# A table stage with its loads spread, its last transfers on two queues, and its rows scaled by minus two

## The chip, the cores and the metric

The kernel runs on one core of one Trainium2 chip. The metric is the device time of one execution in microseconds. The core has five engines that run their own instruction streams and wait for each other by semaphores: TensorE (PE; its weight loads are shown as PEld), VectorE (DVE), ScalarE (ACT), GpSimd (POOL) and SyncE (SP), which here only issues transfers. Sixteen DMA engines move data between the device memory, the on-chip SBUF and the PSUM banks.

## The reference, cut to what matters

Inputs are `x` (32 batches of 256 rows of 256 numbers) and a context `ctx` (32 batches of 77 rows of 256). Every batch is aligned by dynamic time warping: distances between the context rows and the normalised rows of `x`, a table of costs, a path back through it, and the context rows added to the rows of `x` along the path. A mixture of experts follows.

```python
def _layernorm(x, axis=-1, eps=1e-05):
    m = jnp.mean(x, axis=axis, keepdims=True)
    v = jnp.var(x, axis=axis, keepdims=True)
    return (x - m) / jnp.sqrt(v + eps)
...
            aa = jnp.sum(a * a, axis=-1)[:, None]
            bb = jnp.sum(b * b, axis=-1)[None, :]
            ab = a @ b.T
            return jnp.sqrt(jnp.maximum(aa + bb - 2.0 * ab, 0.0))
...
                    r = d_ij + jnp.minimum(jnp.minimum(up, left), diag)
...
    x = x + _L0_xattn_ref(ctx_1024, _layernorm(x, axis=-1))
    x = x + _L0_ffn_ref(_layernorm(x, axis=-1), L0_ffn_Wr, L0_ffn_br, ...)
```

Here `a` is the context and `b` the normalised rows. The feed-forward part picks one of 8 experts a row by a router, normalises, and multiplies by that expert's two matrices.

## The kernel before, in words

The program has three large parts: (1) the distances of all 32 batches, (2) the cost table, the path and the weights' conversion, (3) the routing, a sort of the rows by expert, and the experts' products tile by tile. The change lies in the first part and where it passes to the second.

**The batch pipeline.** Every engine runs the function `pipeline`: a list of pairs (lag, stage); in step s it runs each stage for batch s minus its lag, in the order of the list. All 32 steps are written out. Sets of buffers are 4 for inputs and distances, 2 for the normalised rows and the banks. A batch goes as follows.

- SP loads `x` (line 301) and `ctx` (304). `x` of batch b + 4 is asked for once batch b has been normalised (`reload_x`).
- VectorE takes the statistics (`statistics`, line 735; `moments`, 742), adds EPS (`variance`, 747), ScalarE takes the root (`deviations`, 553), VectorE inverts it and refines it by one Newton step (752 to 768), stores a product for the router (`take_spread`, 772) and normalises the 256 rows (`normalise`, 802).
- ScalarE squares the normalised rows and the context rows and sums them (`squares`, 563 and 564).
- TensorE turns context and rows (`turn`, 1188 and 1194), ScalarE copies both to SBUF (`read_turned`, 570 and 572), and TensorE multiplies them (`products`, 1206). The eight rows 96 to 103 of the same product are the router's logits. A second bank takes the row norms, spread over 77 partitions by a product with the identity (1210), and the context's logits (1213).
- ScalarE adds the context norms to the row norms (`sum_norms`, 579). VectorE forms minus two times the product plus these (`square_dist`, 811), bounds it below (`guard`, 817), and makes a guess of the inverse root from its bits in two operations (824, 829). ScalarE takes the root and squares it (594, 599); GpSimd corrects the root by the residue (`residue`, 485 and 488; `finish_dist`, 494). For the last three batches (LATE) VectorE does this after its pipeline.
- TensorE turns the logit rows of the distances back (`turn_logits`, 1221), ScalarE keeps them (587).

**From the distances to the table.** Each distance tile has 77 rows and 4 segments of 64 columns. Batches 0 to 25 are stored to device memory (line 323), and read back as rows of the cost table in two groups, batches 0 to 15 and 16 to 25, with four loads a group, one for each segment (`load_cost`, 341). The four loads of a group stand together in SP's queue, behind the store of batch 17 and of batch 27. Batches 26 to 31 go directly from the distance tile to the table, with four transfers a batch (328). VectorE begins the table (line 856 on) when all of these have landed.

**Around it.** At the start GpSimd clears buffers and makes constants (442 to 468); its longest piece fills the cost table (468). TensorE begins when all constants are made and the small inputs have landed (1177). ScalarE's queue also loads the experts' first matrices, one every four batches (546), and behind its pipeline ScalarE squares them (608). SP loads the second matrices after the last direct transfer (293).

## Time and profile before

| | |
|---|---|
| median of 3 runs | 865.75 us (865.59 to 865.95) |
| the profiled execution | 864.1 us |
| its span, first to last instruction | 862.3 us |
| mean granted TensorE clock | 0.889 |
| busy: PE, DVE, ACT, POOL | 662.3, 637.9, 444.2, 283.3 us |
| first and last L1206 group | 15.82 and 138.75 us |
| VectorE's first instruction of the table part | 164.07 us |

The span is counted from the first instruction; all positions in the text are us from there. A row of a timeline gives the start, the length, the engine, the line in the program, the operation with what it writes and reads, how many were merged, and in brackets how long the engine was idle before it and what ended that. SPq and ACTq are transfers as their queues issue them; their length is that of the issue. Instructions of one engine overlap, so the distance from start to start tells the cost of one better than its length. A granted clock of 1.00 is 2.4 GHz, 0.50 is 1.2 GHz.

### The profile page before, as it was taken

The numbers are of one execution on the slowest core, as the hardware profiler recorded it, in microseconds if no ns is written. First come the engines' busy times: TensorE is split into PE (matmuls) and PEld (weight loads), VectorE is DVE, ScalarE is ACT, GpSimd is POOL, SyncE is SP. The second block draws the span as 40 slices with busy tenths as digits, with TensorE's granted clock in tenths as the row PEclk, the third lists the DMA queues.
The fourth block names the chain that finished last, engine by engine and source line by source line (L and its number), as shares of the span: only waits on it lengthen the run. The fifth ranks groups of instructions, "written<-read, shape, count | busy, mean of one in ns | idle before, by whom it ended". The sixth has DMA issues, their size and how long they took to land.

```text
span 862.3 us, 18713 instructions
## 1 busy us (share of the span) xinstructions
PE 662.3 (77%) x5073; PEld 546.3 (63%) x5074; DVE 637.9 (74%) x1969; ACT 444.2 (52%) x1057; POOL 283.3 (33%) x434
## 2 busy tenths in 40 slices
PE   3767774007886567750599999999999999999993
PEld 2656553003332266540498988898898989989883
DVE  7999867399998879884467777777777777777762
ACT  3888759446787534431344444444444444444440
POOL 5466644156640005777012222222222222222111
PEclk9999958557999777775699999999999999999997
DMA  4657762751022063785301111111111111111100
GB/s 157 188 166 212 174 157 44 141 181 17 16 75 75 0 189 111 244 269 188 110 26 32 52 50 50 49 49 42 48 30 48 49 49 50 51 51 51 29 10 1
DMA packets 74265, 76.10 MB, mean 88 GB/s; under 512 B 25896, under 2 KB 67821, under 8 KB 73966
## 3 DMA queue, kind: packets, MB, share of 16 engines
q1 hardware_dynamic: 65078, 49.90, 21.8%
q0 software_dynamic: 6944, 17.01, 5.6%
q10 hardware_dynamic: 2176, 8.39, 3.2%
q8 instruction: 31, 0.51, 0.3%
q14 instruction: 36, 0.29, 0.1%
HBM read 52.16 MB, written 23.22 MB: 87 GB/s over the span
## 4 chain that ended last, share of the span: by engine, by line
PE 53%; DVE 21%; POOL 10%; issue 6%; DMA 4%; ACT 2%; SPq 2%; DVEq 0%; POOLq 0%; ACTq 0%
PE bank L1322 8%; PE bank L1323 8%; PE bank L1324 8%; PE bank L1340 8%; PE bank L1341 8%; PE bank L1339 8%; POOL sorted_rows L524 7%; DVE work L956 4%; DVE work L880 3%; DMA w_mem<-in_x 3%; POOL work L507 2%; PE bank L1306 2%; PE bank L1206 1%; SPq L328 1%; DVE w_mem L802 1%
## 5 line engine op out<-in xcount | busy, mean ns | idle before, releaser
L720 ACT ACTIVATE work<-bank,b_s,relu_scale 128x256 f32<-128x256 f32 x312 | 159.0, 560 | 202.3 <-PE bank L1324 199.4
L533 POOL DMA_INDIRECT out<-work x78 | 86.5, 1109 | 355.0 <-DVE work L1162 334.3
L1322 PE MATMUL bank<-work,w_mem 128*128 128x256 f16 x624 | 170.9, 274 | 1.1 <-DVE work L1135 1.1
L1323 PE MATMUL bank<-work,w_mem 128*128 128x256 f16 x624 | 170.9, 274 | 0.0
L1324 PE MATMUL bank<-work,w_mem 128*128 128x256 f16 x624 | 170.8, 274 | 0.0
L1341 PE MATMUL bank<-w_mem 128*128 x624 | 170.2, 273 | 0.0
L1340 PE MATMUL bank<-w_mem 128*128 x624 | 170.2, 273 | 0.0
L1339 PE MATMUL bank<-w_mem 128*128 x624 | 170.1, 273 | 0.0
L1145 DVE CAST w_mem<-work 128x512 f16<-128x512 f32 x156 | 66.4, 426 | 116.6 <-ACT work L720 115.2
L1147 DVE TENSOR_TENSOR w_mem<-work,w_mem 128x512 f16<-128x512 f32 x156 | 108.0, 692 | 5.4
L1240 PE MATMUL bank<-w_mem,diag 128*128 128x512 f32 x128 | 70.6, 635 | 20.2 <-ACT w_mem L627 10.1
L524 POOL DMA_INDIRECT sorted_rows<-work x48 | 47.1, 981 | 78.4 <-DVE work L1072 64.1
L1322 PEld LDWEIGHTS bank<-work,w_mem 128*128 x624 | 61.3, 98 | 8.9 <-issue 1.5
L1324 PEld LDWEIGHTS bank<-work,w_mem 128*128 x624 | 61.3, 98 | 7.3
L1323 PEld LDWEIGHTS bank<-work,w_mem 128*128 x624 | 61.3, 98 | 7.2
L1340 PEld LDWEIGHTS bank<-w_mem 128*128 128x128 f16 x624 | 61.0, 98 | 7.1
L1339 PEld LDWEIGHTS bank<-w_mem 128*128 128x128 f16 x624 | 61.0, 98 | 7.1
L1341 PEld LDWEIGHTS bank<-w_mem 128*128 128x128 f16 x624 | 61.0, 98 | 7.1
L709 ACT ACTIVATE work<-bank,b_s,g_s 128x256 f32<-128x256 f32 x78 | 39.8, 560 | 49.0 <-PE bank L1306 49.0
L1206 PE MATMUL bank<-w_mem 128*104 128x256 f32 x128 | 39.6, 438 | 29.6 <-ACT w_mem L572 29.6
L1240 PEld LDWEIGHTS bank<-w_mem,diag 128*128 128x128 f32 x128 | 24.6, 202 | 48.3 <-issue 40.9
L1268 PE MATMUL bank<-b_all,work 128*128 128x256 f32 x128 | 43.1, 500 | 14.3 <-DMA b_all<-in_ctx 8.1
(218 smaller groups left out, 1298.1 us busy)
## 6 DMA issues: line engine op xcount, KB each, us to landing
work<-sorted_rows SPq DMA_DIRECT2D x39, 260.0 KB, 2.7
w_mem<-in_x SPq DMA_DIRECT2D x32, 256.0 KB, 3.4
w_mem<-in_L_ffn_W ACTq DMA_DIRECT2D x8, 1024.0 KB, 7.0
w_mem<-in_L_ffn_W SPq DMA_DIRECT2D x8, 1024.0 KB, 9.1
work<-in_x SPq DMA_DIRECT2D x6, 1024.0 KB, 7.0
w_mem<-in_ctx SPq DMA_DIRECT2D x32, 77.0 KB
b_all<-in_ctx SPq DMA_DIRECT2D x8, 308.0 KB
sorted_rows<-pad_rows SPq DMA_DIRECT2D x9, 260.0 KB, 3.6
```

The lines of the kernel that those rows point to most:

```text
L524: gp.indirect_dma_start(sorted_dram, bass.IndirectOffsetOnAxis(ap=slot[:, g % SETS, t:t + 1], axis=0), rows[g % SETS][:, t, :], None).then ...
L533: gp.indirect_dma_start(out_rows, bass.IndirectOffsetOnAxis(ap=tile_in[:, q, t, C_ID:C_ID + 1].bitcast(I32), axis=0), y_o[:, q % OUTS, t, ...
L720: last = sc.activation(h_f[:, j, (c % 2) * TR:(c % 2 + 1) * TR], bank[1 + j][:, (c % 2) * TR:(c % 2 + 1) * TR], ACT.Relu, bias=b1_s[:, bas ...
L1145: ve.tensor_copy(hi, h_f[:, j, :]).then_inc(sig["h_hi_ready"], 1)
L1147: ve.tensor_tensor(lo, h_f[:, j, :], hi, ALU.subtract).then_inc(sig["hs_ready"], 1)
L1240: te.matmul(LOW[j][:, :], diag[:, n % 2, :], mem_f[:, at + j * 512:at + (j + 1) * 512], start=True, stop=False)
L1322: te.matmul(to, hi, x_hi[:, u, d, :], start=(d == 0), stop=False)
L1323: te.matmul(to, hi, x_lo[:, u, d, :], start=False, stop=False)
L1324: last = te.matmul(to, lo, x_hi[:, u, d, :], start=False, stop=(d == KD - 1))
L1339: te.matmul(to, h_hi[:, u, c, ts], hi, start=(c == 0 and t == 0), stop=False)
L1340: te.matmul(to, h_hi[:, u, c, ts], lo, start=False, stop=False)
L1341: last = te.matmul(to, h_lo[:, u, c, ts], hi, start=False, stop=(c == KF - 1 and t == TT - 1))
```

## The change

- The four table loads of a group are issued one per batch, behind the stores of four consecutive batches, instead of together.
- Of the direct transfers of batches 28 to 31 (SHARED), two of four are issued by ScalarE after its pipeline.
- Four clears and the block of ones move from GpSimd to VectorE's start; the buffer `norms` and its clear are gone. TensorE waits for the ones and the identity alone, and ScalarE for the clears at its first root, behind its first weight load.
- EPS is the bias of ScalarE's root. The Newton step is arranged anew and yields minus two times the inverse deviation; rows are normalised with it, so the product is already minus two times the one needed. The row norm, which was a sum of squares on ScalarE, follows from the same factor in two small VectorE operations (`norm_square`, `norm`). TensorE adds it in the product's own bank.
- `square_dist` adds the context norm and bounds in one operation, without the eight logit rows, which ScalarE copies apart (`keep_rows`). The guess of the inverse root takes one operation on the bits.
- `take_spread` becomes two operations over all batches behind the loop.

The core of the diff:

```diff
+        def store_direct(eng, b, q, k):
+            eng.dma_start(cost[32 * QUAD[k] + b:32 * QUAD[k] + b + 1, 1 + LAG * k:1 + LAG * k + T, 1:SW + 1],
+                          dist[0:T, q, k, 1:SW + 1]).then_inc(sig[f"direct_stored{q}"], 16)
...
-                    for k in range(SEG):
...
+                    for k in range(SEG if b < SHARED else SEG // 2):
+                        store_direct(sp, b, q, k)
...
-                    if b == min(last + 1, B - 1):
-                        load_cost(first, last)
...
+                    if last + 1 <= b < last + 1 + SEG:
+                        load_cost(first, last, b - last - 1)
+            def load_cost(first, last, k):
...
-                for k in range(SEG):
...
+                if k == 0:
...
+                sp.dma_start(cost[32 * QUAD[k] + first:32 * QUAD[k] + last, 1 + LAG * k:1 + LAG * k + T, :].rearrange("p t j -> p (t j)"),
+                             dist_dram[first:last, k:k + 1, :, :].rearrange("b k t j -> b (k t j)")).then_inc(sig["cost_loaded"], 16)
...
-            gp.memset(c_t, 0.0).then_inc(sig["a_cleared"], 1)
-            gp.memset(norms, 0.0).then_inc(sig["a_cleared"], 1)
-            gp.memset(c_logits[:, :, :], 0.0).then_inc(sig["a_cleared"], 1)
-            gp.memset(dist, BIG).then_inc(sig["a_cleared"], 1)
             gp.memset(cost, BIG).then_inc(sig["cost_filled"], 1)
...
-                sc.activation(dev[:, q, :], mv[:, q, :, 1], ACT.Sqrt).then_inc(sig["dev_ready"], 1)
+                if i * AR + q == 0:
+                    act.wait_ge(sig["a_cleared"], 4)
+                act.wait_ge(sig["moments_ready"], i * AR + q + 1)
+                sc.activation(dev[:, q, :], mv[:, i * AR + q, :, 1], ACT.Sqrt, bias=eps_t[:, :]).then_inc(sig["dev_ready"], 1)
...
-                act.wait_ge(sig["xn_ready"], b + 1)
-                for t in range(2):
-                    sc.activation(junk_x[:, u, t, :], xn[:, u, t, :], ACT.Square, accum_out=xx[:, u, t:t + 1])
                 sc.activation(junk_c[:, u, :], cg[:, q, :], ACT.Square, accum_out=cc[:, q, :]).then_inc(sig["sq_ready"], 1)
...
+            def keep_rows(i, q):
                 b, u = i * AR + q, q % 2
...
                 act.wait_ge(sig["dist_done"], b + 1)
-                sc.activation(norms[0:T, u, :], bank[6 + u][0:T, 0:S], ACT.Identity, bias=cc[:, q, :]).then_inc(sig["norms_ready"], 1)
-                sc.activation(c_logits[0:T, bass.ds(b, 1), :].rearrange("p b e -> p (b e)"), bank[6 + u][0:T, S:S + E], ACT.Copy)\
+                sc.activation(l_rows[:, q, :], bank[4 + u][W0:TW, 0:S], ACT.Copy).then_inc(sig["l_rows_ready"], 1)
...
-            act.wait_ge(sig["a_cleared"], 4)
...
+            act.wait_ge(sig["tables_made"], 1)
+            for b in range(SHARED, B):
+                act.wait_ge(sig["dist_ready"], b + 1)
+                for k in range(SEG // 2, SEG):
+                    store_direct(act, b, b % AR, k)
...
+            ve.memset(ones_f[:, :], 1.0).then_inc(sig["ones_made"], 1)
+            ve.memset(c_t, 0.0).then_inc(sig["a_cleared"], 1)
+            ve.memset(eps_t[:, :], EPS).then_inc(sig["a_cleared"], 1)
+            ve.memset(c_logits[:, :, :], 0.0).then_inc(sig["a_cleared"], 1)
+            ve.memset(dist, BIG).then_inc(sig["a_cleared"], 1)
...
-            def variance(i, q):
-                dve.wait_ge(sig["moments_ready"], i * AR + q + 1)
-                ve.tensor_scalar(mv[:, q, :, 1], mv[:, q, :, 1], EPS, None, ALU.add).then_inc(sig["var_ready"], 1)
...
+            def newton_product(i, q):
+                dve.wait_ge(sig["newton_chain"], (i * AR + q) * 3 + 1)
+                ve.scalar_tensor_tensor(out=newton[:, q, :], in0=mv[:, i * AR + q, :, 1], scalar=EPS, in1=rstd[:, q, :], op0=ALU.add, op1=ALU.mult)\
+                    .then_inc(sig["newton_chain"], 1)
...
-                dve.wait_ge(sig["newton_chain"], (i * AR + q) * 4 + 4)
-                ve.tensor_tensor(rstd[:, q, :], rstd[:, q, :], newton[:, q, :], ALU.mult).then_inc(sig["rstd_ready"], 1)
...
-            def take_spread(i, q):
-                dve.wait_ge(sig["rstd_ready"], i * AR + q + 1)
-                ve.scalar_tensor_tensor(out=spread[:, bass.ds((i * AR + q) * AT, AT)], in0=rstd[:, q, :], scalar=-0.5, in1=mv[:, q, :, 1],
-                                        op0=ALU.mult, op1=ALU.mult).then_inc(sig["spread_ready"], 1)
...
+                dve.wait_ge(sig["newton_chain"], (i * AR + q) * 3 + 3)
+                ve.scalar_tensor_tensor(out=rstd_2[:, i * AR + q, :], in0=newton[:, q, :], scalar=-3.0, in1=rstd[:, q, :], op0=ALU.add, op1=ALU.mult)\
+                    .then_inc(sig["rstd_ready"], 1)
...
+            def norm_square(i, q):
+                b = i * AR + q
+                after(dve, sig["dist_done"], b - 3)
+                dve.wait_ge(sig["rstd_ready"], b + 1)
+                ve.tensor_tensor(xx[:, q, :], rstd_2[:, b, :], rstd_2[:, b, :], ALU.mult).then_inc(sig["xx_squared"], 1)
+            def norm(i, q):
+                b = i * AR + q
+                dve.wait_ge(sig["xx_squared"], b + 1)
+                ve.tensor_scalar(xx[:, q, :], xx[:, q, :], -0.25 * D * EPS, float(D), ALU.mult, ALU.add).then_inc(sig["xx_ready"], 1)
...
-                ve.scalar_tensor_tensor(out=d2[:, r, :], in0=bank[4 + u][0:TW, 0:S], scalar=-2.0, in1=norms[:, u, :],
-                                        op0=ALU.mult, op1=ALU.add).then_inc(sig["d2_raw"], 1)
...
+                dve.wait_ge(sig["sq_ready"], b + 1)
+                dve.wait_ge(sig["l_rows_ready"], b + 1)
+                ve.tensor_scalar(d2[:, r, :], bank[4 + u][0:T, 0:S], cc[:, q, :], TINY, ALU.add, ALU.max).then_inc(sig["d2_ready"], 1)
...
+            def inverse_root(i, q):
...
+                ve.tensor_scalar(rsq[:, r, :].bitcast(I32), d2[:, r, :].bitcast(I32), -0.5, float(0x5F3759DF - (1 << 23)), ALU.mult, ALU.add)\
                     .then_inc(sig["rsq_ready"], 1)
...
+            pipeline(dve, B, AR, [(2, invert), (5, square_dist), (2, newton_product), (1, moments), (2, newton_square),
+                                  (5, inverse_root), (2, newton_apply), (0, statistics),
+                                  (2, normalise), (2, norm_square), (2, centre_router), (2, small_terms), (2, norm)], peel=B // AR)
+            link(ve.scalar_tensor_tensor(out=spread[:, :], in0=mv.rearrange("p b t m -> p (b t) m")[:, :, 1], scalar=EPS, in1=rstd_2.rearrange("p b t -> p (b t)"),
+                                         op0=ALU.add, op1=ALU.mult))
+            ve.tensor_scalar(spread[:, :], spread[:, :], 0.25, None, ALU.mult).then_inc(sig["spread_ready"], 1)
...
-            pe.wait_ge(sig["const_made"], N_CONST)
...
+            pe.wait_ge(sig["ones_made"], 1)
...
-                pe.wait_ge(sig["sq_ready"], b + 1)
-                for t in range(2):
-                    te.matmul(bank[6 + u][0:T, t * P:(t + 1) * P], xx[:, u, t:t + 1].to_broadcast([P, T]), ident[:, :], start=True, stop=True)
+                pe.wait_ge(sig["xx_ready"], b + 1)
+                for t in range(AT):
+                    te.matmul(bank[4 + u][0:T, t * P:(t + 1) * P], xx[:, q, t:t + 1].to_broadcast([P, T]), ident[:, :], start=False, stop=True,
+                              skip_group_check=True)
...
+                pe.wait_ge(sig["l_rows_ready"], b + 1)
                 for t in range(AT):
-                    last = te.transpose(bank[2 + u][:, S + t * TW:S + (t + 1) * TW], d2[:, r, t * P:(t + 1) * P], ident[0:TW, 0:TW])
+                    last = te.transpose(bank[2 + u][:, S + t * E:S + (t + 1) * E], l_rows[:, q, t * P:(t + 1) * P], ident[0:E, 0:E])
```

How the order of the instructions moves is shown at three places. First VectorE, from one inversion to the normalised rows and the norm, one step in the middle of the pipeline; `w_mem` holds all buffers of this stage, `bank` is PSUM. Before:

```order
L752 RECIPROCAL w_mem<-w_mem 128x2
L811 SCALAR_TENSOR_TENSOR w_mem<-bank,w_mem 104x256
L756 TENSOR_TENSOR w_mem<-w_mem 128x2
L742 BN_AGGR w_mem<-w_mem 128x2 x2
L817 TENSOR_SCALAR w_mem<-w_mem 77x256
L760 TENSOR_TENSOR w_mem<-w_mem 128x2
L747 TENSOR_SCALAR w_mem<-w_mem 128x2
L824 TENSOR_SCALAR w_mem<-w_mem 77x256
L764 TENSOR_SCALAR w_mem<-w_mem 128x2
L772 SCALAR_TENSOR_TENSOR spread<-w_mem 128x2
L829 TENSOR_SCALAR w_mem<-w_mem 77x256
L768 TENSOR_TENSOR w_mem<-w_mem 128x2
```

The same step of VectorE after the change, with the statistics and the normalisation behind it (L735 and L802 before, L740 and L807 now):

```order
L752 RECIPROCAL w_mem<-w_mem 128x2
L815 TENSOR_SCALAR w_mem<-bank,w_mem 77x256
L756 SCALAR_TENSOR_TENSOR w_mem<-w_mem 128x2
L746 BN_AGGR w_mem<-w_mem 128x2 x2
L761 TENSOR_TENSOR w_mem<-w_mem 128x2
L821 TENSOR_SCALAR w_mem<-w_mem 77x256
L766 SCALAR_TENSOR_TENSOR w_mem<-w_mem 128x2
L740 BN_STATS w_mem<-w_mem 128x6 x2
L807 TENSOR_SCALAR w_mem<-w_mem 128x256 x2
L773 TENSOR_TENSOR w_mem<-w_mem 128x2
L779 TENSOR_SCALAR w_mem<-w_mem 128x2
```

Of the twelve rows ahead of the statistics seven are left, and two small ones (L773, L779) follow the normalisation.

Second SP's queue at the end of the pipeline; `dist_rows` is the device memory of the distances, `work` holds the cost table, 1x77x64 is a direct transfer and 10x5005 a table load. Before:

```order
L304 DMA w_mem<-in_ctx 77x256
L323 DMA dist_rows<-w_mem 77x4x65 x4
L328 DMA work<-w_mem 1x77x64 x8
L341 DMA work<-dist_rows 10x5005 x4
L328 DMA work<-w_mem 1x77x64 x16
L293 DMA w_mem<-in_L_ffn_W 128x8x256 x6
```

The same end of SP's queue after the change (the pair of one table load and two direct transfers stands four times):

```order
L309 DMA w_mem<-in_ctx 77x256
L328 DMA dist_rows<-w_mem 77x4x65 x4
L286 DMA work<-w_mem 1x77x64 x8
L345 DMA work<-dist_rows 10x5005
L286 DMA work<-w_mem 1x77x64 x2
...
L298 DMA w_mem<-in_L_ffn_W 128x8x256 x6
```

The four loads are apart now, and 8 of the 16 transfers behind them have left the queue.

Third ScalarE behind its pipeline: the last root, logits and square, and the squares of the weights. Before:

```order
L599 ACTIVATE w_mem<-w_mem 77x256
L594 ACTIVATE w_mem<-w_mem 77x256
L587 ACTIVATE x_logits<-bank 128x16
L599 ACTIVATE w_mem<-w_mem 77x256
L608 ACTIVATE w_mem,ssq<-w_mem 128x2048 x8
L612 ACTIVATE w_bound<-bank 128x8
```

The same place of ScalarE after the change:

```order
L589 ACTIVATE w_mem<-w_mem 77x256
L583 ACTIVATE x_logits<-bank 128x16
L594 ACTIVATE w_mem<-w_mem 77x256
L286 DMA work<-w_mem 1x77x64 x8
L602 ACTIVATE w_mem,ssq<-w_mem 128x2048 x8
L606 ACTIVATE w_bound<-bank 128x8
```

The eight direct transfers (L286) stand ahead of the squares of the weights (L608 before, L602 now).

## Rows read from the trace of the kernel before

**Rows 1.** The chain that ended last, 90 to 170 us: start, us, what

```profile
101.72 13.06 DMA w_mem<-in_x
...
138.75 1.08 PE bank L1206 x4
...
157.79 5.86 DMA work<-w_mem
...
164.07 1.12 DVE work L856
```

**Rows 2.** Timeline of PE, L1206: start, us, engine line op, [idle before <-releaser]

```profile
15.82 2.00 PE L1206 MATMUL bank<-w_mem 128*104 128x256 f32 x4 [0.90 <-ACT w_mem L572]
...
26.63 1.08 PE L1206 MATMUL bank<-w_mem 128*104 128x256 f32 x4 [0.60 <-ACT w_mem L572]
...
29.77 1.08 PE L1206 MATMUL bank<-w_mem 128*104 128x256 f32 x4 [0.60 <-ACT w_mem L572]
...
103.45 1.48 PE L1206 MATMUL bank<-w_mem 128*104 128x256 f32 x4 [1.58 <-ACT w_mem L572]
...
129.01 1.08 PE L1206 MATMUL bank<-w_mem 128*104 128x256 f32 x4 [0.60 <-ACT w_mem L572]
```

**Rows 3.** Busy time by stretch: us, PE, PEld, DVE, ACT, POOL, PEclk, DMA share, GB/s

```profile
70.00:90.00 20.00, 14.64 (x116) 12.39 (x114) 20.00 (x90) 17.57 (x78) 14.27 (x18) 1.00 0.71 218
...
110.00:130.00 20.00, 15.21 (x65) 12.37 (x66) 12.47 (x60) 10.74 (x48) 8.29 (x11) 0.55 0.64 158
...
150.00:160.00 10.00, 0.33 (x2) 0.36 (x2) 0.00 (x0) 9.40 (x10) 0.00 (x0) 0.50 0.73 48
```

**Rows 4.** Timeline of DVE, one step of the loop

```profile
77.85 0.74 DVE L735 BATCH_NORM_STATS2 w_mem<-w_mem 128x6 f32<-128x256 f32 x2
...
79.92 0.25 DVE L817 TENSOR_SCALAR w_mem<-w_mem 77x256 f32<-77x256 f32 x1
80.10 0.14 DVE L760 TENSOR_TENSOR w_mem<-w_mem 128x2 f32<-128x2 f32 x1
80.17 0.15 DVE L747 TENSOR_SCALAR w_mem<-w_mem 128x2 f32<-128x2 f32 x1
80.28 0.29 DVE L824 TENSOR_SCALAR w_mem<-w_mem 77x256 int32<-77x256 int32 x1
...
80.63 0.28 DVE L829 TENSOR_SCALAR w_mem<-w_mem 77x256 int32<-77x256 int32 x1
...
80.90 0.74 DVE L735 BATCH_NORM_STATS2 w_mem<-w_mem 128x6 f32<-128x256 f32 x2
```

**Rows 5.** Timeline of ACT, the squares of the rows

```profile
86.07 0.42 ACT L563 ACTIVATE w_mem<-w_mem 128x256 f32<-128x256 f32 x1
...
86.89 0.40 ACT L564 ACTIVATE w_mem<-w_mem 77x256 f32<-77x256 f32 x1
```

**Rows 6.** Waits of DVE, 0 to 170 us: engine, line <- waited for: us, times, longest

```profile
DVE w_mem L735 <- DMA w_mem<-in_x: 13.4, 5, 5.7
```

**Rows 7.** The loads of x, line L301: from issue to landing

```profile
DMA to landing us min/median/max: 2.6/3.4/13.1
```

**Rows 8.** Timeline of all engines, the first 16 us

```profile
4.71 6.29 DVE L747 TENSOR_SCALAR w_mem<-w_mem 128x2 f32<-128x2 f32 x1
...
6.33 4.64 POOL L468 MEMSET work<- 128x5460 f32 x1
...
12.61 0.99 PE L1177 MATMUL bank<-wr,ones_f 128*128 128x8 f32 x4 [12.61 <-DMA br<-in_L_ffn_br]
...
12.89 0.72 DVE L802 TENSOR_SCALAR w_mem<-w_mem 128x256 f32<-128x256 f32 x2
```

**Rows 9.** Timeline of SP, the direct transfers

```profile
136.95 6.79 SPq L328 DMA_DIRECT2D work<-w_mem  x8
...
145.44 13.13 SPq L328 DMA_DIRECT2D work<-w_mem  x16
```

**Rows 10.** Timeline of ACT, the squares of the weights

```profile
183.19 1.91 ACT L608 ACTIVATE w_mem<-w_mem 128x2048 f32<-128x2048 f32 x1 [22.74 <-DMA w_mem<-in_L_ffn_W]
```

More of the change, by code:

```diff
@@ L54 @@
 GROUPS = ((0, 16), (16, 26))
+SHARED = 28
 DIRECT = GROUPS[-1][1]
@@ L326, in store_dist @@
                         sp.wait_ge(sig["tables_made"], 1)
-                    for k in range(SEG):
-                        sp.dma_start(cost[32 * QUAD[k] + b:32 * QUAD[k] + b + 1, 1 + LAG * k:1 + LAG * k + T, 1:SW + 1],
-                                     dist[0:T, q, k, 1:SW + 1]).then_inc(sig[f"direct_stored{q}"], 16)
+                    for k in range(SEG if b < SHARED else SEG // 2):
+                        store_direct(sp, b, q, k)
                 for first, last in GROUPS:
-                    if b == min(last + 1, B - 1):
-                        load_cost(first, last)
-            def load_cost(first, last):
-                if first == 0:
+                    if last + 1 <= b < last + 1 + SEG:
+                        load_cost(first, last, b - last - 1)
+            def load_cost(first, last, k):
+                if first == 0 and k == 0:
                     sp.wait_ge(sig["tables_made"], 1)
-                for r in range(AR):
-                    sp.wait_ge(sig[f"dist_stored{r}"], 16 * len(range(r, last, AR)))
-                for k in range(SEG):
-                    sp.dma_start(cost[32 * QUAD[k] + first:32 * QUAD[k] + last, 1 + LAG * k:1 + LAG * k + T, :].rearrange("p t j -> p (t j)"),
-                                 dist_dram[first:last, k:k + 1, :, :].rearrange("b k t j -> b (k t j)")).then_inc(sig["cost_loaded"], 16)
+                if k == 0:
+                    for r in range(AR):
+                        sp.wait_ge(sig[f"dist_stored{r}"], 16 * len(range(r, last, AR)))
+                sp.dma_start(cost[32 * QUAD[k] + first:32 * QUAD[k] + last, 1 + LAG * k:1 + LAG * k + T, :].rearrange("p t j -> p (t j)"),
+                             dist_dram[first:last, k:k + 1, :, :].rearrange("b k t j -> b (k t j)")).then_inc(sig["cost_loaded"], 16)
             for u in range(AR):
@@ L442, in _ @@
             link(gp.memset(ident[:, :], 0.0))
+            gp.affine_select(out=ident[:, :], in_=ident[:, :], compare_op=ALU.not_equal, fill=1.0, base=0,
+                             pattern=[[-1, P]], channel_multiplier=1).then_inc(sig["ident_made"], 1)
             link(gp.memset(tri[:, :], 1.0))
@@ L455, in _ @@
             gp.iota(pad_rows[:, C_ID:C_ID + 1].bitcast(I32), [[0, 1]], base=NTOK, channel_multiplier=0).then_inc(sig["const_made"], 1)
-            gp.affine_select(out=ident[:, :], in_=ident[:, :], compare_op=ALU.not_equal, fill=1.0, base=0,
-                             pattern=[[-1, P]], channel_multiplier=1).then_inc(sig["const_made"], 1)
             gp.affine_select(out=minus_h[:, :], in_=minus_h[:, :], compare_op=ALU.not_equal, fill=-1.0, base=0,
@@ L798, in normalise @@
                 after(dve, sig["xt_done"], b - 1)
-                after(dve, sig["sq_ready"], b - 1)
                 dve.wait_ge(sig["rstd_ready"], b + 1)
                 for t in range(AT):
-                    last = ve.tensor_scalar(xn[:, u, t, :], xg[:, q, t, :], mv[:, q, t, 0:1], rstd[:, q, t:t + 1], ALU.subtract, ALU.mult)
+                    last = ve.tensor_scalar(xn[:, u, t, :], xg[:, q, t, :], mv[:, b, t, 0:1], rstd_2[:, b, t:t + 1], ALU.subtract, ALU.mult)
                 last.then_inc(sig["xn_ready"], 1)
@@ L1198, in products @@
                 b, u = i * AR + q, q % 2
-                after(pe, sig["d2_raw"], b - 1)
+                after(pe, sig["d2_ready"], b - 1)
                 after(pe, sig["c_logits_kept"], b - 1)
```

76 lines of the change are left out of this document (24 added, 52 removed).

## The prediction

> **What bounds the kernel now.** I read the chain of waits first, for the stretch in which the changed lines run [rows 1]. The reader sees three kinds of link there. A load of x lasts 13.06 us from 101.72 on. The last first product (L1206) of the batch pipeline starts at 138.75. Then a queue of small transfers follows, whose last one is issued at 157.79 and lands 5.86 later, and only then, at 164.07, does VectorE begin the table. So three pieces of time can change: up to the first L1206 at 15.82 [rows 2], the 122.9 us from there to the last at 138.75, and the 25.3 us from there to 164.07. What follows 164.07 does the same work in the same order, and I move it unchanged.
>
> Next the timeline of TensorE [rows 2], for the pace. There are 32 L1206 groups, one a batch, each ended by a wait for ScalarE's copy L572. The shortest distance is 3.14 (26.63 to 29.77), with 0.60 of waiting: that is a round of TensorE's products and transposes, ScalarE's copy, and back. From 29.77 to 103.45, 20 batches, the mean is 3.68. From 103.45 to 129.01 four batches take 25.6. The stretches [rows 3] say why. In 70 to 90 VectorE is busy 20.00 of 20 us, ScalarE 17.57, GpSimd 14.27: VectorE sets the pace. In 110 to 130 no engine is full, the granted clock is 0.55 (1.08 becomes 2.00 for the same four matmuls, as in the first of rows 2), and the 13.06 us load stands just before. VectorE waited for x 13.4 us in all, five times, 5.7 at the most [rows 6].
>
> **The change, part by part.** The sum is made against the profiled execution, 864.1 us (span 862.3).
>
> *The step on VectorE.* An undisturbed step lasts 3.05 (77.85 to 80.90) [rows 4]. By the distances from start to start L817 is 0.18, L747 0.11, and L824, L764 and L772 together 0.35. These five go: 0.64. Two operations on two columns come (the norm from the squared factor); their nearest row is L760, 0.07, and the second waits at once for the first, for which I add 0.08: 0.22. L811 stays one pass from the PSUM over 256 columns, and is left as it was. The spread becomes two operations after the loop, off the path. New floor: 3.05 - 0.64 + 0.22 = 2.63. Above its floor the step was held up by 3.68 - 3.05 = 0.63 on the mean. If all of this stays, 3.26; if the hold-ups shrink with the operations, TensorE's round of 3.14 sets the pace. I take 3.2.
>
> *The step on ScalarE.* Two squares of rows go: 86.07 to 86.89, 0.82 [rows 5]. At 17.57 of 20 busy and 3.68 a batch its step was 3.2, and becomes 2.4. The copy of the eight logit rows takes the place of L579 with the same 256 columns, at nothing. ScalarE also no longer waits for the normalised rows ahead of its copy. That gain is in the pace already; 2.4 lies under 3.14. TensorE's transposes of 8 instead of 104 rows lie in the 0.60 that it waits anyway.
>
> *The table loads.* Before, four of them stand in SP's queue ahead of a load of x; now one a batch. The pace of 25.6 us for four batches against 4 x 3.14 = 12.6 shows what this burst costs, stall and low clock together: 13.0. Each of four batches now has one load of a quarter ahead of its x. I keep 3.5 for stalls and clock in the whole stage: about a quarter of 13.0. Bounds: 0 and 13.
>
> *First batch interval.* The first three take 26.63 - 15.82 = 10.81; less 2 x 3.14 the first, on the low clock, was 4.5; I keep it. Middle piece: 4.5 + 30 x 3.2 + 3.5 = 104.0 instead of 122.9: -18.9.
>
> *The start.* VectorE's L747 was held from 4.71 for 6.29 us, until GpSimd's fill of the cost table (6.33 + 4.64) was through [rows 8]. L747 is gone, and four clears ahead of that fill go to VectorE, where x is still under way. From 4.71 to 6.33 the clears that now leave held it, 1.6 us at least; I take 2, as the first was running already, so the fill ends near 9. If the normalisation L802 is held until then, it starts near 9.6 instead of 12.89, and the first product 2.9 later as before, at 12.5: -3.3. A second condition is the small loads: TensorE waited for them until 12.61. The weight load on ScalarE's queue, which ran beside them, is now issued from the start, so I expect them near 10. Bounds: 0, if they still land at 12.6, and -5. VectorE's clears cost nothing as long as they end before x arrives; if they are held like L747, the start gains 1 less.
>
> The Trainium skill, "SBUF — State Buffer", section "Who interferes with whom", says that a VectorE operation with two SBUF inputs is held only by a GpSimd operation that reads SBUF, and one in a 2-port mode by any. By this rule the fill, which only writes, holds L802 but not the two-input steps ahead of it, and the start is the 12.5 above; by the plain reading of the row (everything is held) it would be 0.8 later. L747, a one-input operation, being held by the fill agrees with the rule; no row shows a two-input one beside it.
>
> *The direct transfers.* SP issues 8 from 136.95, then the four table loads, and 16 from 145.44 in 13.13 us, 0.82 each [rows 9]. Of these 16, ScalarE's queue now takes 8, and the table loads stand between the others. By issue alone SP ends 8 x 0.82 = 6.6 us earlier. The last landing of 5.86 shows that the queue behind was full as well: in 150 to 160 the DMA share is 0.73 for only 48 GB/s, beside 218 GB/s at 0.71 in 70 to 90 [rows 3]. These are the table loads of ten rows, and they must still all be moved. I take -5.0, between 0 (engines bound) and -10 (the backlog goes too).
>
> On ScalarE the eight transfers wait for the last distances, and eight squares of the weights are queued behind them. At the latest these start when SP's last transfer is issued, 157.79 - 5 = 152.8, and last 8 x 1.91 = 15.3 and a little more. Who waits for them? The next squares, and those waited 22.74 us for their own load, until 183.19 [rows 10], which moves with the end to 178. About 10 us of cover are left, so the cost is nothing; without that cover it would be up to 5.
>
> Sum: -3.3 - 18.9 - 5.0 = -27.2, so 864.1 becomes 836.9. The median of the three runs lies 1.65 above the profiled one: 838.5.
>
> **The rivals.** *VectorE and GpSimd still hold each other up.* For it: mean 3.68 against a floor of 3.05. If a step stays at 3.55, 30 x 0.35 = 10.5 come back: 849. Against it: VectorE would have 0.9 us of slack in each.
>
> *The end is bound by the DMA engines.* Then the second queue gives nothing: +5.0, 843.5. For it: the share of 0.73 at 48 GB/s. Against it: SP issues from 136.95 to 158.6 almost without a pause, 24 times 0.82. The Trainium skill, "DMA: Bandwidth & Descriptors", section "Issuing engines are not separate DMA queues", states this rival as a rule: a second issuing engine saves only the issue time, which is usually small beside the transfer. Here the rows show 19.9 us of issue, which is not small; by the rule the time would be the 843.5, by the issue row 837.
>
> *The table loads do not become harmless.* Spread, they delay four loads of x instead of two, and the stall and the low clock stay: 13.0 instead of 3.5, and the clock takes some batches more, say 9 us: 857. For it: the loads move the same bytes in the same ring as x.
>
> *Slower: x is late in every batch.* A buffer of x is asked for when its batch is normalised, and read two steps later, less the statistics and normalisation of that step (0.67 + 0.72): with 3.14 there are 4.9 us for a load that takes 3.4 in the median [rows 7]. A faster pace asks for more at once: 218 GB/s at 3.68 would be 255. If the mean load grows over 6.0 (2 x 3.68 - 1.4), the pace is that of before; at 8 it is 4.7 a batch: 31 x 4.7 = 145.7 in place of 104, 838.5 + 41.7 = 880. For it: the 13.06. Against it: DMA was 0.71 busy at 218 GB/s, so 255 would be 0.83, still under full.
>
> **How the numbers follow.** My forecast has 0.58; VectorE held up 0.14; the end bound by DMA 0.13; table loads 0.10; slower 0.05. The forecast's own range is 830 to 847. With the best bounds together (start -5, pace 3.14, end -8) it would be 829. At the other end I go to 854, past the held-up case, which leaves about half of the table-load case and the slower one out. Faster by more than 0.2%, which is what a measurement of this kernel can tell: 0.94, as all cases but the last are. Within: 0.02. Slower: 0.04.
>
> **What would show it.** In the profile of the changed kernel: first L1206 near 12.5 (later than 15: the start was wrong); distances of 3.1 to 3.3 through the middle, with VectorE under 90% busy (3.5 and 100%: the first rival); no wait for x over 2 us, clock at 1.00 around the batches that follow the table loads; last L1206 near 116 to 117 and VectorE's table start some 20 us behind it (25: the end was bound by DMA); ScalarE's second group of squares still waiting for its load; and 698 us from the table's start to the end. A different figure in this last piece would make the forecast wrong at its base.

## The result, and the profile after

The changed kernel takes 862.67 us in the median of nine runs (859.61 to 864.21), the kernel before 867.11 on the same chip (865.3 to 869.32): a ratio of 0.994, with a 95% interval of 0.9923 to 0.9956. It is faster, by 4 us where 27 were forecast. Its profiled execution lasted 862.98 us, with a span of 861.1.

The chain of waits (start, us, what) has the three marks of [rows 1]:

```profile
98.47 7.85 DMA w_mem<-in_x
...
108.72 6.70 DMA w_mem<-in_x
...
116.86 9.21 DMA w_mem<-in_x
...
139.22 1.08 PE bank L1200 x4
...
150.89 10.01 DMA work<-w_mem
...
161.31 1.12 DVE work L851
```

Three loads of x now stand in the chain instead of the one of 13.06. The last first product (L1200, which was L1206) comes at 139.22, not earlier than the 138.75 of before. The table starts at 161.31, 2.8 us earlier.

| stretch, us | before | forecast | after |
|---|---|---|---|
| up to the first product | 15.8 | 12.5 | 14.4 |
| first to last product | 122.9 | 104.0 | 124.8 |
| last product to the table | 25.3 | 20.3 | 22.1 |
| table to the end | 698.2 | 698.2 | 699.8 |

**The start.** The timeline (start, us, engine, line, idle before and its releaser):

```profile
10.05 0.72 DVE L807 TENSOR_SCALAR w_mem<-w_mem 128x256 f32<-128x256 f32 x2
...
11.35 0.99 PE L1170 MATMUL bank<-wr,ones_f 128*128 128x8 f32 x4 [11.35 <-DMA br<-in_L_ffn_br]
...
14.44 1.15 PE L1200 MATMUL bank<-w_mem 128*104 128x256 f32 x2 [0.78 <-ACT w_mem L569]
```

The normalisation moved from 12.89 [rows 8] to 10.05, but TensorE still waits for the small load br, the router's bias.

**The step.** TensorE's first products, deep in the stage, and one step of VectorE beside GpSimd:

```profile
84.53 1.08 PE L1200 MATMUL bank<-w_mem 128*104 128x256 f32 x4 [0.56 <-ACT w_mem L569]
88.40 1.08 PE L1200 MATMUL bank<-w_mem 128*104 128x256 f32 x4 [0.56 <-ACT w_mem L569]
```

```profile
71.31 0.15 DVE L773 TENSOR_TENSOR w_mem<-w_mem 128x2 f32<-128x2 f32 x1
71.49 0.59 DVE L779 TENSOR_SCALAR w_mem<-w_mem 128x2 f32<-128x2 f32 x1
71.99 0.15 DVE L752 RECIPROCAL w_mem<-w_mem 128x2 f32<-128x2 f32 x1
...
72.45 0.50 DVE L756 SCALAR_TENSOR_TENSOR w_mem<-w_mem 128x2 f32<-128x2 f32 x1
...
73.03 0.12 DVE L761 TENSOR_TENSOR w_mem<-w_mem 128x2 f32<-128x2 f32 x1
...
73.28 0.68 DVE L766 SCALAR_TENSOR_TENSOR w_mem<-w_mem 128x2 f32<-128x2 f32 x1
```

```profile
71.32 0.73 POOL L482 TENSOR_TENSOR w_mem<-w_mem 77x256 f32<-77x256 f32 x1 [1.25 <-ACT w_mem L594]
72.19 0.73 POOL L485 TENSOR_TENSOR w_mem<-w_mem 77x256 f32<-77x256 f32 x1
73.07 0.86 POOL L493 TENSOR_TENSOR w_mem<-w_mem 77x256 f32<-77x256 f32 x1
```

The distance is 3.87, and from 57.48 to 103.85 there are twelve steps of it. In the step of VectorE and GpSimd, add start and duration on both engines. L779 ends at 72.08 and GpSimd's L482 at 72.05; L756 ends at 72.95 and L485 at 72.92; L766 ends at 73.96 and L493 at 73.93. Three operations on two columns each last until a GpSimd operation is through: together 1.77, where L773, L752 and L761 beside them take 0.12 to 0.15. That is some 1.3 us of a step. The step shown is no exception: from 50 to 98 us these three lines start 37 times, each time while a GpSimd operation is under way, and each time they end 0.01 to 0.04 behind it.

The busy times by stretch, to set beside [rows 3] (us, PE, PEld, DVE, ACT, POOL, granted clock, DMA share, GB/s):

```profile
70.00:90.00 20.00, 14.56 (x109) 11.76 (x108) 19.83 (x74) 14.20 (x54) 11.70 (x16) 1.00 0.60 184
110.00:130.00 20.00, 14.25 (x80) 11.35 (x80) 14.50 (x57) 11.11 (x42) 8.82 (x12) 0.83 0.80 169
150.00:160.00 10.00, 0.00 (x0) 0.00 (x0) 0.00 (x0) 9.08 (x9) 0.00 (x0) 0.50 0.56 48
```

VectorE executes 74 operations in 70 to 90 instead of 90, and is as full as before: 19.83 of 20. ScalarE and GpSimd are busy for less: 14.20 and 11.70 instead of 17.57 and 14.27.

### The profile page after: what moved, and what is told of

It is laid out like the page before. It is cut to its first block, busy times and chain, and to the rows that moved or that the text cites. A ratio compares the mean times of both kernels' runs of the same rounds, so it can differ in the third digit from the quotient of the medians.

```text
span 861.1 us, 18396 instructions
## 1 busy us (share of the span) xinstructions
PE 668.5 (78%) x5073; PEld 549.0 (64%) x5074; DVE 634.8 (74%) x1880; ACT 428.7 (50%) x929; POOL 279.0 (32%) x429
## 4 chain that ended last, share of the span: by engine, by line
PE 53%; DVE 23%; POOL 9%; issue 6%; DMA 6%; SPq 1%; ACT 1%; DVEq 0%; POOLq 0%; ACTq 0%
PE bank L1317 8%; PE bank L1318 8%; PE bank L1319 8%; PE bank L1336 8%; PE bank L1335 8%; PE bank L1334 8%; POOL sorted_rows L523 7%; DVE work L951 4%; DVE work L875 3%; DMA w_mem<-in_x 3%; POOL work L506 2%; DVE w_mem L807 2%; PE bank L1301 2%; DVE w_mem L740 1%; DMA work<-w_mem 1%
## 5 line engine op out<-in xcount | busy, mean ns | idle before, releaser
L1335 PEld LDWEIGHTS bank<-w_mem 128*128 128x128 f16 x624 | 61.1, 98 | 7.1
L1334 PEld LDWEIGHTS bank<-w_mem 128*128 128x128 f16 x624 | 61.1, 98 | 7.1
L1336 PEld LDWEIGHTS bank<-w_mem 128*128 128x128 f16 x624 | 61.1, 98 | 7.0
L1263 PE MATMUL bank<-b_all,work 128*128 128x256 f32 x128 | 47.0, 536 | 11.3 <-DMA b_all<-in_ctx 5.2
L1200 PE MATMUL bank<-w_mem 128*104 128x256 f32 x128 | 38.3, 426 | 18.6 <-ACT w_mem L569 18.6
```

Source lines behind the costliest of these rows:

```text
L1334: te.matmul(to, h_hi[:, u, c, ts], hi, start=(c == 0 and t == 0), stop=False)
L1335: te.matmul(to, h_hi[:, u, c, ts], lo, start=False, stop=False)
L1336: last = te.matmul(to, h_lo[:, u, c, ts], hi, start=False, stop=(c == KF - 1 and t == TT - 1))
```

## The experiments

**One GpSimd operation a batch.**

```
 residue:
-    gp.tensor_tensor(corr, d2, root2, subtract)
-    gp.tensor_tensor(corr, corr, rsq, mult)
 finish_dist:
-    gp.tensor_tensor(dist, corr, root, add)
+    gp.tensor_tensor(dist, root2, root, add)
```

> Of the three GpSimd operations on a batch only the last one, the addition that writes the distances, is left; the subtraction and the multiplication of the root's correction are left out, so the distances are the uncorrected ones. VectorE's own instructions are unchanged. Theory A (VectorE's small operations are held by GpSimd's): of the three holds in a step of the changed kernel (0.59, 0.50 and 0.68 where such an operation takes about 0.07) two go, about 0.95 us, so VectorE's step of 3.86 falls below the 3.14 of the early batches and the pace is 3.1 to 3.3. Theory B (VectorE's step is that long by its own chain of write and wait): the pace stays 3.86. By A the 20 steps up to 103.85 shorten by 12 to 14 us and the time is near 850; by B it stays at 863.

This kernel leaves out the correction of the root, so its distances are the uncorrected ones; it is there for the time alone. Measured: 855.69 us, one run. TensorE's timeline in the same part of the stage:

```profile
72.92 1.08 PE L1198 MATMUL bank<-w_mem 128*104 128x256 f32 x4 [0.56 <-ACT w_mem L567]
76.05 1.08 PE L1198 MATMUL bank<-w_mem 128*104 128x256 f32 x4 [0.56 <-ACT w_mem L567]
79.19 1.08 PE L1198 MATMUL bank<-w_mem 128*104 128x256 f32 x4 [0.56 <-ACT w_mem L567]
```

The pace is 3.14, although VectorE's work was not touched: theory A. The time fell by less than A said. The faster stage waits for x in its middle (steps of 5.01 and 4.80 between 53.69 and 63.50), and x comes late near its end as before: the last seven steps take 35.6.

**The small tiles in PSUM.**

```
-    rstd = area(AR, AT)
+    rstd = bank[6][:, 0:AR * AT]          # PSUM
+    xx_raw = bank[6][:, 32:32 + AR * AT]
-    tensor_tensor(xx, rstd_2, rstd_2, mult)
-    tensor_scalar(xx, xx, -0.25 * D * EPS, D, mult, add)
+    tensor_tensor(xx_raw, rstd_2, rstd, mult)
+    tensor_scalar(xx, xx_raw, 0.5 * D * EPS, D, mult, add)
     # the context's logits move from bank 6 + u to bank 4 + u
```

> The reciprocal (rstd) and the square for the norm now lie in a PSUM bank that only VectorE uses; GpSimd still does its three operations, and VectorE executes the same number of instructions. The small operations thereby read at most one operand from SBUF. Theory A (small operations with two SBUF inputs, or in a two-port mode, are held by GpSimd's reading of SBUF): the three holds go, and the pace is 3.1 to 3.4 instead of 3.86, the time 848 to 855. Theory B (VectorE's own chain): 3.86 or a little more, time 863 to 866. Theory C (the hold only moves on to the long SBUF operations, the normalisation and the inverse root): the small ones are short, but those two grow by as much as the others lost; pace 3.6 to 3.9, time 858 to 863.

Measured: 855.96 us, ratio 0.9875 (0.9839 to 0.991), clear of the changed kernel's 0.994 (0.9923 to 0.9956) and 1 us above theory A's range. VectorE and GpSimd in two steps of it:

```profile
78.66 0.94 DVE L808 TENSOR_SCALAR w_mem<-w_mem 128x256 f32<-128x256 f32 x1
79.52 0.15 DVE L774 TENSOR_TENSOR bank<-w_mem,bank 128x2 f32<-128x2 f32 x1
79.71 0.16 DVE L780 TENSOR_SCALAR w_mem<-bank 128x2 f32<-128x2 f32 x1
...
84.57 0.14 DVE L757 SCALAR_TENSOR_TENSOR w_mem<-w_mem,bank 128x2 f32<-128x2 f32 x1
...
85.04 0.14 DVE L767 SCALAR_TENSOR_TENSOR w_mem<-w_mem,bank 128x2 f32<-128x2 f32 x1
```

```profile
78.73 0.72 POOL L486 TENSOR_TENSOR w_mem<-w_mem 77x256 f32<-77x256 f32 x1
79.59 0.72 POOL L494 TENSOR_TENSOR w_mem<-w_mem 77x256 f32<-77x256 f32 x1
...
84.15 0.72 POOL L483 TENSOR_TENSOR w_mem<-w_mem 77x256 f32<-77x256 f32 x1 [0.69 <-ACT w_mem L595]
85.02 0.72 POOL L486 TENSOR_TENSOR w_mem<-w_mem 77x256 f32<-77x256 f32 x1
```

L780 (L779 before) runs in the middle of GpSimd's L494, 79.59 to 80.31, and takes 0.16 instead of 0.59. L757 (L756) and L767 (L766) run inside L483 and L486 and take 0.14 each instead of 0.50 and 0.68. From 18 to 100 us these three start 24 times with at least 0.2 us of a GpSimd operation still to come, and take 0.14 to 0.16 each time. Part of theory C is seen too: the normalisation L808, from SBUF to SBUF, lasts 0.94 beside L486 instead of some 0.4. But there is room for that now. 21 of the 31 steps are 3.14, and VectorE is busy 61.1 us of the 70 from 20 to 90 (68.5 in the changed kernel). So the hold by GpSimd made the pace of 3.86; moving operands to another place ended it, with their sizes and the number of operations unchanged.

The Trainium skill, "SBUF — State Buffer", section "Who interferes with whom", says that a VectorE operation with two SBUF inputs contends with a GpSimd operation that reads SBUF, and one in a 2-port mode, which a tensor_scalar can enter, with any; that whichever is issued first holds the shared ports for its whole length while the other waits; and that an operation with at most one SBUF input outside those modes does not contend. The traces agree: L756 and L766 (two inputs, 0.50 and 0.68) and L779 (a tensor_scalar, 0.59) are held, and L757, L767 and L780 with an operand in PSUM (0.14, 0.14, 0.16) are not.

**All direct transfers on SP.**

```
-SHARED = 28
+SHARED = B
```

> All the direct transfers are issued by SP again, none by ScalarE; the rest is the changed kernel's. Theory i (the end is bound by issuing, 0.82 us each): the eight that ScalarE took come back into SP's row, 6.6 us, and the stretch from the last first product to VectorE's table start grows from 22.1 to 28 or 29, the time to 869. Theory ii (the end is bound by the DMA engines, which work off table loads in packets of 20,020 bytes, ten of them on ten engines): the last landing stays where it is, the stretch is 22 to 23.5, the time 863 to 864.

Measured: 862.19 us, ratio 0.9949 (0.9925 to 0.9974), the same as the changed kernel. The chain of its end:

```profile
157.90 0.78 SPq L286
158.72 3.44 DMA work<-w_mem
...
162.57 1.12 DVE work L851
```

SP issues until 158.7 instead of 151.7, and the last landing takes 3.44 instead of 10.01: the end is 21.9 (from 140.69) against 22.1. Theory i's 28 or 29 fell, and the end and the time are those of theory ii, or a little less. Its cause is not shown by this: with SP alone the chain runs along SP's issues almost to the end. The packet records show where the issue time that ScalarE took over went. The last two table loads took 2.3 and 3.3 us from first to last packet here, and 4.0 and 3.9 where ScalarE's queue had transfers of its own under way; the mean packet of 20,020 bytes took 1.83 here and 3.30 and 3.04 there.

**Table loads in runs of 256 bytes.**

```
-  cost[rows, 1 + LAG*k : 1 + LAG*k + T, :]  <-  dist_dram[rows, k, :, :]
+  cost[rows, 1 + LAG*k : 1 + LAG*k + T, 1:SW+1]  <-  dist_dram[rows, k, :, 1:SW+1]
```

> The table loads leave out the unused first column of each row, so that a row no longer is one run of 20,020 bytes but 77 runs of 256 bytes; bytes almost the same, same queues and order. Theory ii (long packets sit in front of the loads of x and of the direct transfers on the engines that hold them, and leave six of sixteen engines idle): the waits for x of batches 27 to 31 (2.02, 2.40, 0.91 and 1.94, 7.3 in all) shrink to some 2, the end stretch from 22.1 to about 19; time 855 to 859. Rival (the same bytes in many more, shorter runs take the engines longer): the waits for x stay or grow, the end stretch is 24 or more, time 865 to 870. Theory i (issue-bound end): the end stays 22, and only the waits may change.

Measured: 872.96 us, ratio 1.008 (1.0053 to 1.0107), slower than before the change. Two loads of x take 9.19 and 11.96 in the chain, the end is 28.7. In 145 to 165, 4,218 packets of 256 bytes (those of the direct transfers among them) took 64 ns each, 271 us of the engines' time together. The rival was right, and the time lies beyond its range: cut this finely, the same bytes take the engines longer.

**The table loads together again.**

```
-  if last + 1 <= b < last + 1 + SEG: load_cost(first, last, b - last - 1)
+  if b == last + 1: for k in range(SEG): load_cost(first, last, k)
```

> The changed kernel, but the four table loads of a group are issued together again, behind the distances of one batch, as in the kernel before. Theory P (spreading moves the stall and removes none, since the same rows of 20,020 bytes pass the same queue as x): the last seven steps took 35.3 before the change and 35.4 after it, and take 35 here; time 861 to 864. Theory Q (spreading removes about 9 us, as the prediction had it): they take 43 to 45 and the time is 869 to 872.

Measured: 866.07 us, ratio 0.9977 (0.9949 to 1.0004), against 862.67 and 0.994; the intervals touch. The last seven steps took 31.3, so neither theory had the figure (35, or 43 to 45), and the median lies between their ranges. The profiled executions, 861.2 and 861.1 of span, are equal, by other ways. The chain of this one:

```profile
102.47 11.51 DMA w_mem<-in_x
...
135.20 1.08 PE bank L1201 x4
...
147.38 13.55 DMA work<-w_mem
...
161.34 1.12 DVE work L852
```

One load of x takes 11.51 instead of three that take 6.7 to 9.2, the last product comes 4.0 earlier, and the end is 26.1 instead of 22.1. In these two executions spreading moved 4 us from the end into the stage and saved nothing. This one, 863.02 us, is among the shorter of its kernel, whose median is 3 us longer; so the medians leave room for some 3 us of gain, not for the 9 of theory Q.

**Quarters of w1** (with the tiles in PSUM).

```
-  ScalarE, every 4th batch: dma_start(w1_mem[expert], w1[expert])
+  SP, every batch: dma_start(w1_mem[quarter of expert], w1[quarter of expert])
```

> The kernel with the two small tiles in PSUM, and the loads of the first weights (w1) issued as one quarter a batch on SP instead of a whole one every four batches on ScalarE. With the tiles in PSUM alone the steps are 3.14 and VectorE waits for x at batches 11, 15, 23 (1.95, 2.40, 1.62) and 27 to 31 (3.33, 1.59, 2.60, 1.68, 2.84). Theory R (x stands behind the megabyte of w1 on the DMA engines): the waits at 11, 15 and 23 go, those of 27 to 31 shrink by a third or more; the stretch from first to last product falls from 117.4 to 105 to 111, the time to 846 to 851. Theory S (the engines have too many bytes to move, whenever they are asked for): the waits spread over more batches, the stretch stays 115 to 118, the time 853 to 857.

Measured: 850.3 us, ratio 0.9792 (0.9755 to 0.9829), clear of the 0.9875 with the tiles in PSUM alone. VectorE's waits for x from 10 us to 135, with tiles in PSUM alone and here (total, times, longest):

```profile
DVE w_mem L741 <- DMA w_mem<-in_x: 18.4, 10, 3.3
```

```profile
DVE w_mem L742 <- DMA w_mem<-in_x: 11.7, 5, 4.6
```

The waits in mid-stage are gone (theory R), and the stretch is 114.0, more than R's 105 to 111. Those of the last batches did not shrink: 0.29, 1.22, 4.64, 3.66, 1.89, 11.7 in all after 12.0. There S holds, since the DMA engines are 0.91 taken while x is late (the last two figures are the DMA share and GB/s):

```profile
96.00:122.00 26.00, 18.37 (x86) 14.29 (x84) 13.77 (x63) 11.49 (x43) 9.81 (x14) 0.60 0.91 161
```

**Table loads in runs of 2,856 bytes.**

```
+  .rearrange("p (a t) j -> p a (t j)", a=7)[:, :, 1:11 * (SW + 1)]
```

> As the kernel with quarters of w1, and each table load written as seven runs of 2,856 bytes a row instead of one of 20,020 (the first, unused column of each run is left out), so that ten rows can lie on sixteen engines. Theory ii' (the end is bound by ten engines that work off 30 rows at 2.97 us while six are idle): 89 engine-us on sixteen instead of ten, the end stretch falls from 24 to 19 to 21, time some 4 us under that of the kernel with quarters alone. Rival (shorter runs cost more, as the 256-byte runs did at 64 ns each with an end stretch of 28.7): end 24 or more, time the same or up to 4 us longer.

Measured: 849.12 us, ratio 0.9796 (0.9752 to 0.984), as without it; end 23.4 after 22.1. Theory ii' failed, and the rival's time held. The packet records show part of why: the 40 rows of the last group took 112 us of the engines' time in 280 runs instead of 100 in 40, and no more packets were under way at a time (7.0 to 7.6 on the mean, 7.2 to 7.9 without it). Which engine took a packet is not in the records. By the Trainium skill, "DMA: Bandwidth & Descriptors", section "Why a DMA increments its semaphore by 16 and not by 1", the count of engines is the largest number up to 16 that divides the slowest dimension of both sides, still ten rows here, so it would have stayed ten; no run here shows that directly.

**The small loads first.**

```
 load_x(0); load_c(0)
+the five small loads
 load_x(1..3); load_c(1..3)
-the five small loads
```

> As the kernel with quarters of w1, and the five small loads are issued behind the first batch's two loads instead of behind those of four batches. With the tiles in PSUM alone TensorE began at 10.57, when the last small load had landed (issued at 6.60), while the first batch was normalised at 10.34. Theory T (the small loads set the start): the first product comes at 12 to 12.5 instead of 13.66, and the time is 1 to 1.5 us under that of the kernel with quarters alone. Rival (x of the next batches is then late by as much): the first product is earlier, but the second and third batch follow later, and the time is the same.

Measured: 847.93 us, ratio 0.9763 (0.9725 to 0.98); the interval overlaps that of quarters alone. The first product comes at 12.22, where theory T had it; but the quarters alone had already brought it to 12.79, and the 0.6 that is left can't be told in the times.

**w1 ahead of the table loads, and fewer rows in the last table.**

```
-  one quarter of w1 a batch
+  quarters 4*b//3 up to 4*(b+1)//3 - 1
```

> As the kernel with small loads first (small tiles in PSUM, quarters of w1), but four quarters of w1 are issued in every three batches, so that the last one goes out with batch 23, ahead of the first table load. In the kernels with one quarter a batch x was late at batches 28 to 31 by 2.64, 4.90, 2.71 and 0.10, while between 96 and 122 us the DMA engines were 90% taken, 39% of their time by w1 and 13 to 16% by table loads. Theory U (there the sum of the two is too much): the waits of 28 to 31 shrink to 1 or 2 in all, the stretch from first to last product from 115.9 to 105 to 109, the time is 841 to 844. Rival (the early batches have no room: with 245 GB/s asked for, x comes late from batch 8 on): the waits come earlier, the stretch stays, the time is 846 to 850.

Measured: 847.45 us, ratio 0.9772 (0.9745 to 0.9799). Its profiled stretch is 106.4, as theory U said, but with waits of 4.50, 2.63, 0.94 and 0.84 left, 8.9 in all instead of U's 1 or 2. The ratio is not below that of the small loads first (0.9763). The profiled execution, 843.27, was one of the shortest, so U is not shown in the time.

The second edit starts from this kernel and cuts the rows of the last table load:

```
-GROUPS = ((0, 16), (16, 26))
+GROUPS = ((0, 16), (16, 24))
```

> As the kernel with w1 ahead of the table loads, with the second table of rows cut to batches 16 to 23: its four loads of eight rows go out two batches earlier, and batches 24 to 31 instead of 26 to 31 use direct transfers, 32 instead of 24. Theory ii (the end is bound by the table loads' long packets, behind which the last direct transfers lie): with four instead of three of the rows' loads done two batches earlier the end stretch falls from about 23 to 17 to 20, the time by 3 to 5 us. Rival (the direct transfers themselves, 0.8 us of issue and 77 runs of 256 bytes each, bound the end): SP falls behind by 8 x 0.8, and the end stretch stays or grows to 25 or more.

Measured: 843.27 us, ratio 0.9727 (0.9702 to 0.9751), the fastest kernel here, 2.7% under the one before. Its chain:

```profile
88.15 11.45 DMA w_mem<-in_x
...
135.39 6.73 DMA work<-w_mem
142.53 1.12 DVE work L860
```

The last landing is 6.73, the end 19.9 instead of 23.7 in the kernel it came from (theory ii), while a load of x pays for the earlier table loads with 11.45. In the two profiled executions the one cancels the other: the table starts at 142.53 here and at 142.26 there. The medians differ by 4.2 us, and the intervals of the two ratios just overlap, so a gain over that kernel is likely and not shown.

**No direct transfers.**

```
-GROUPS = ((0, 16), (16, 26))
+GROUPS = ((0, 16), (16, 32))
```

> As the kernel with w1 ahead of the table loads, without direct transfers: all distances go through DRAM, and the second table's four loads take the sixteen rows of batches 16 to 31 at the very end, each row of 20,020 bytes on an engine of its own and no other transfer beside them. Where ten rows a load met the direct transfers of two queues, the ten packets of the last three loads took 2.46, 3.30 and 3.04 us on the mean (1.69 to 1.83 where SP issued all the direct transfers). Theory V (an engine works off long packets slower when the other queue's transfers meet them): the sixteen packets of a load take 1.5 to 1.9, the four loads 7 to 8 us behind the last store's 2.5, the end stretch is 17 to 20 and the time 840 to 844. Rival (the round trip through DRAM is what costs): the last store and the loads stand behind the distances without overlap, the end stretch is 23 or more, the time 847 to 851.

Measured: 846.51 us, ratio 0.9781 (0.9759 to 0.9803), end 23.4, the rival's. Theory V fell: the packets took 1.74 in the first load, but 2.54 to 2.61 in the next three, with no other queue about. A long packet behind others of its kind is slow too; the kernel before shows the same in its last group, 1.77 in the first load and 2.49 to 2.50 in the next three. Why the end of the changed kernel has 3.0 to 3.3 where SP alone has 1.8 stays open in its mechanism.

## Why the prediction missed

*The step on VectorE* failed. Its cut of the work was about right: without the holds a step is 3.87 less 1.3, 2.57, where the floor was put at 2.63. What failed is "Above its floor the step was held up by 3.68 - 3.05 = 0.63 on the mean. If all of this stays, 3.26": a mean was carried over as a constant, with the most it could be as its upper end. The hold is no quantity of its own. It is as many of the held kind of operation as start while GpSimd is at work, each until GpSimd's operation ends. In the changed order three of them meet all three of GpSimd's, in every step, and the hold doubled to 1.3 as the work shrank. (GpSimd's start follows ScalarE's root, which follows VectorE's moments, so the meeting repeats; that this chain fixes it was argued, not tried.) The prediction cited the Trainium skill's rule on which operations are held for the start, and didn't go through the step with it. Against the 3.2 this costs 10.8 us in the 23 steps up to 103.85.

The price stood in the trace of the kernel before, one step ahead of the undisturbed one:

```profile
75.97 0.73 DVE L760 TENSOR_TENSOR w_mem<-w_mem 128x2 f32<-128x2 f32 x1
...
76.96 0.69 DVE L772 SCALAR_TENSOR_TENSOR spread<-w_mem 128x2 f32<-128x2 f32 x1
```

```profile
75.84 0.84 POOL L494 TENSOR_TENSOR w_mem<-w_mem 77x256 f32<-77x256 f32 x1
76.92 0.72 POOL L485 TENSOR_TENSOR w_mem<-w_mem 77x256 f32<-77x256 f32 x1 [0.23 <-ACT w_mem L599]
```

L760 ends at 76.70 and L494 at 76.68, L772 at 77.65 and L485 at 77.64, where the two take 0.14 and 0.15 in the step of [rows 4]. That step is not quite undisturbed: in it L756 takes 0.29 and ends at 79.84, where L494 ends at 79.82.

The first rival, "VectorE and GpSimd still hold each other up", names the cause; its size, 3.55, was too small. The reason given against it, 0.9 us of slack a step, was no protection: the holds took it and 0.3 more.

*The table loads*: 3.5 was taken between 0 and 13. The last seven steps took 35.4, 13.0 more than at 3.2, as much as the upper bound: 9.5 us above the term. The granted clock in 110 to 130 is 0.83, not 1.00. The third rival is right that spreading doesn't make the loads harmless; the run with the loads together shows it within 3 us. But the 13.0 are not the table loads' alone, as prediction and rival have it. From 100 to 125 us the DMA engines were 0.91 taken: 0.31 by packets of 1,024 bytes (x and the context), 0.29 by those of the table loads, 0.17 by w1, asked for at 95.40 and 114.30, and 0.13 by the distances' stores. With w1 moved ahead the last seven steps took 29.5 instead of 36.4, in one profiled execution each, a short one of the one kernel and a long one of the other. How the 13.0 divide stays open.

*The start*: -1.4 instead of -3.3. The first condition held: the normalisation was ready at 10.05. The second, "I expect them near 10", did not: br, issued last at 6.63, landed at 11.2, while a megabyte of w1, issued at 0.79, was moved as well. With w1 in quarters br landed at 9.6 and the product came at 12.8; with the small loads first too, at 12.2.

*The direct transfers*: -3.2 instead of -5.0, and not by the second queue, which is worth nothing (21.9 without it). The second rival was right that the second queue gives nothing. The rule of the Trainium skill that was cited beside it ("DMA: Bandwidth & Descriptors", section "Issuing engines are not separate DMA queues") is that a second issuing engine saves only issue time. The runs agree: SP issued until 151.7 instead of 158.7, and the end did not move. The step counted the saved issue time as time of the path, but the table loads' packets took longer by as much. The 3.2 come from the table loads that left the end (26.1 with them together), and in the profiled executions the stage paid them back.

*After the table*: 699.8 instead of 698.2; in the other runs it is 698.0 to 700.3, and why it grew stays open. Together: 10.8 + 9.5 + 0.5 (the first interval) + 1.9 + 1.8 + 1.6 = 26.1, the distance from 836.9 to the profiled 862.98.

What was right: ScalarE sets no pace without the squares of the rows (14.20 of 20 busy, some 2.7 a step where 2.4 was put down), the weight squares have their cover (they wait 12.26 for their load instead of 22.74 [rows 10], so it shrank but held), and VectorE's clears cost nothing, done by 2.86.

## What to carry to other kernels

Where two engines hold each other up, don't carry a mean hold-up over to changed code: lay out which of the held kind of operation will start beside which of the other engine's, and price each up to the other's end. An operand of a small operation that moves to PSUM can be worth more than operations saved: here it took 0.7 us from every step in the middle of the stage, where the operations saved had taken nothing from the pace. A transfer that is cut up or issued from another queue still needs its time on the engines, so ask first whether they are idle in that stretch.

## What the runs showed that was not expected

An operation on two columns, 0.15 us by itself, took 0.50 to 0.68 beside a GpSimd operation, and 0.14 to 0.16 beside one again with an operand in PSUM. The 20,020-byte packets of the last table loads took 1.6 to 3.3 us on the mean of a load, by what else was under way. Loads of x landed in 3.2 us in the median, but the late ones in 9 to 12, where the DMA share was 0.87 or more. And removing eighteen per cent of VectorE's operations (17 a step became 14) left it 99% busy, since a held operation counts as busy: VectorE's share told nothing about its work.
